# Attention with three residual buffers, variance from the two raw halves of the statistics, and another order of copies, router and loads

### What is the reference?

```python
def attention(x, w_lin):                      # x (4, 2048, 256), 16 heads of 16, 31 taps
    w = softmax((x @ w_lin.T).reshape(B, T, 16, 31))
    # out[t] of a head = sum over k of w[t, k] * x[t - 30 + k]
    ...
x = x + layernorm(attention(layernorm(x), w_lin))
y = layernorm(x)
x = x + layernorm(experts(y) + shared(y))     # 16 experts, top 2; router logits = y @ gate_w.T
```

### What was edited?

- `x2` has three buffers in place of two; the third lies in an area that also holds tiles written only later (`slots`, `share`, `ids`, ...).
- The two `bn_aggr` for each pair of tiles are gone. `bn_stats` gives mean and summed squares of the even and of the odd elements; VectorE adds them with the sign turned (`total`) and takes the difference of the means (`apart`), and GpSimd makes scale and shift of them: a square, a `tensor_scalar`, a sum, a power, a doubling and a product.
- One set of those two operations serves both the statistics of `av` and those of `x2`.
- One `reciprocal` for two tiles in place of two; `am` has its tiles in another order, four equal operations as before.
- ScalarE's step begins with the copy of turned rows, now of i - 6; the logits are copied behind the centring. TensorE has the router between the two products of a step and turns rows behind them.
- The first two loads of turned rows for the shared expert are issued by ScalarE's queue three steps later.

```diff
@@ -64,11 +64,12 @@
...
         logits = sb("logits", [P, NT, GW])
-        slots = sb("slots", [P, NT, TOPK], U32)
-        share = sb("share", [P, NT, TOPK])
-        shgate = sb("shgate", [P, NT])
-        ids = sb("ids", [P, NBK], U32)
-        block_expert = sb("block_expert", [1, NBK + 12], I32)
+        later = Area(ctx, nc, "later", 2496)
+        slots = later.put("slots", [P, NT, TOPK], U32, 0)
+        share = later.put("share", [P, NT, TOPK], F32, 512)
+        shgate = later.put("shgate", [P, NT], F32, 1024)
+        ids = later.put("ids", [P, NBK], U32, 1280)
+        block_expert = later.put("block_expert", [1, NBK + 12], I32, 1856)
         banks = ctx.enter_context(nc.psum_tensor("bank", [P, 8, 512], F32))
@@ -183,24 +184,28 @@
...
         st = sb("st", [P, 2, 2, 6])
-        mv = sb("mv", [P, 2, 2, 2])
+        total = sb("total", [P, 2, 2, 2])
+        apart = sb("apart", [P, 2, 2])
+        spread_by = sb("spread_by", [P, 2, 2])
         rstd = sb("rstd", [P, 2, 2])
...
         xbd = sb("xbd", [P, 2, CB + 1, HS + 1, NG, HC])
-        am = sb("am", [P, 2, NG, CB, 2, J])
+        am = sb("am", [P, 2, CB * NG, 2, J])
         mask = sb("mask", [P, 2, J])
...
         av = sb("av", [P, 2, 2, C])
-        st2 = sb("st2", [P, 2, 2, 6])
-        mv2 = sb("mv2", [P, 2, 4, 2])
+        st2 = sb("st2", [P, 2, 4, 6])
+        total2 = sb("total2", [P, 2, 4, 2])
+        apart2 = sb("apart2", [P, 2, 4])
+        spread_by2 = sb("spread_by2", [P, 2, 4])
         rstd2 = sb("rstd2", [P, 2, 4])
         shift2 = sb("shift2", [P, 2, 4])
-        x2 = sb("x2", [P, 2, 2, C])
-        st3 = sb("st3", [P, 2, 2, 6])
+        x2_two = sb("x2", [P, 2, 2, C])
+        x2 = (x2_two[:, 0], x2_two[:, 1], later.put("x2_third", [P, 2, C], F32, 0)[:])
         yn = sb("yn", [P, 2, 2, C])
@@ -209,17 +214,17 @@
...
         psx_pair, psl_pair, pse_pair = pb[0], (banks[:, 1:3], banks[:, 3:5]), banks[:, 5:7]
+        pso_pair = banks[:, 0:2], banks[:, 2:4]
         pso, psy = (pb[0:2], pb[2:4]), (pb[7][:, 0:C], pb[7][:, C:2 * C])
@@ -280,14 +285,14 @@
...
                 sp.wait_ge(s["x2_ok"], n * 2 + 6)
-                sp.dma_start(x2_d[bass.ds(n * 2, 2)].rearrange("t p c -> p t c"), x2[:, n % 2]).then_inc(s[f"x2_out{n % 2}"], 16)
+                sp.dma_start(x2_d[bass.ds(n * 2, 2)].rearrange("t p c -> p t c"), x2[n % 3]).then_inc(s[f"x2_out{n % 3}"], 16)
...
@@ -295,26 +300,20 @@
...
                 at(h, i - 2, store_x2)
-                if h == 1 and i == 8:
-                    sp.wait_ge(s["psl_full"], HALVES * NPR * 2 + 4)
-                    for n in range(2):
-                        sp.wait_ge(s[f"ynt_first{n}"], 32)
-                    for n in range(2):
-                        load_turned(sp, sems, turned[0], ynt_d, n)
             flow(taps_step, product_step)
             for q in range(2):
-                for name in ("x2_out", "yn_out", "ynt_out"):
+                for name in ("yn_out", "ynt_out"):
                     sp.wait_ge(s[f"{name}{q}"], HALVES * NCH * 8 - (32 if name == "ynt_out" else 0))
+            for q in range(3):
+                sp.wait_ge(s[f"x2_out{q}"], len(range(q, HALVES * NCH, 3)) * 16)
...
@@ -343,35 +343,38 @@
...
-            def scales(n, q, mv_, rstd_, shift_, k, lo, hi):
-                w = hi - lo
-                nc.gpsimd.tensor_tensor(rstd_[:, q, lo:hi], mv_[:, q, lo:hi, 1], eps[:, 0:w], ALU.add).then_inc(s[f"var{k}_ok"], 1)
-                po.wait_ge(s[f"var{k}_ok"], n * 2 + 2)
-                nc.gpsimd.tensor_tensor(rstd_[:, q, lo:hi], rstd_[:, q, lo:hi], neg_half[:, 0:w], ALU.pow).then_inc(s[f"dev{k}_ok"], 1)
+            def scales(n, q, total_, apart_, by, rstd_, shift_, k, lo, hi):
+                part = slice(lo, hi)
+                nc.gpsimd.tensor_tensor(apart_[:, q, part], apart_[:, q, part], apart_[:, q, part], ALU.mult).then_inc(s[f"var{k}_ok"], 1)
+                nc.gpsimd.tensor_scalar(by[:, q, part], total_[:, q, part, 1], -1.0 / 64, 4 * EPS, ALU.mult, ALU.add).then_inc(s[f"var{k}_ok"], 1)
+                po.wait_ge(s[f"var{k}_ok"], n * 3 + 2)
+                nc.gpsimd.tensor_tensor(by[:, q, part], by[:, q, part], apart_[:, q, part], ALU.add).then_inc(s[f"var{k}_ok"], 1)
+                po.wait_ge(s[f"var{k}_ok"], n * 3 + 3)
+                nc.gpsimd.tensor_tensor(by[:, q, part], by[:, q, part], neg_half[:, 0:hi - lo], ALU.pow).then_inc(s[f"dev{k}_ok"], 1)
                 po.wait_ge(s[f"dev{k}_ok"], n + 1)
-                nc.gpsimd.tensor_tensor(shift_[:, q, lo:hi], shift_[:, q, lo:hi], rstd_[:, q, lo:hi], ALU.mult).then_inc(s[f"norm{k}_ok"], 1)
+                nc.gpsimd.tensor_tensor(rstd_[:, q, part], by[:, q, part], by[:, q, part], ALU.add).then_inc(s[f"norm{k}_ok"], 1)
+                nc.gpsimd.tensor_tensor(shift_[:, q, part], total_[:, q, part, 0], by[:, q, part], ALU.mult).then_inc(s[f"norm{k}_ok"], 1)
...
             def scales1(n):
-                po.wait_ge(s["mv_ok"], n * 2 + 2)
-                scales(n, n % 2, mv, rstd, shift, "", 0, 2)
+                po.wait_ge(s["sum_ok"], n * 2 + 2)
+                scales(n, n % 2, total, apart, spread_by, rstd, shift, "", 0, 2)
...
             def scales23(h, i):
-                if i < NCH:
-                    po.wait_ge(s["mv2_ok"], (h * NCH + i) * 2 + 2)
-                if i >= 2:
-                    po.wait_ge(s["mv3_ok"], (h * NCH + i - 2) * 2 + 2)
-                scales(h * (NCH + 2) + i, i % 2, mv2, rstd2, shift2, 2, 0 if i < NCH else 2, 4 if i >= 2 else 2)
+                j = h * (NCH + 2) + i
+                po.wait_ge(s["sum2_ok"], j * 2 + 2)
+                if h * NCH + i >= 4:
+                    po.wait_ge(s["yn_ok"], (h * NCH + i - 4) * 2 + 6)
+                scales(j, i % 2, total2, apart2, spread_by2, rstd2, shift2, 2, 0 if i < NCH else 2, 4 if i >= 2 else 2)
...
                 po.wait_ge(s[f"xr_in{q}"], n // 2 * 16 + 16)
-                if n > 1:
-                    po.wait_ge(s[f"x2_out{q}"], n // 2 * 16)
-                    po.wait_ge(s["yn_ok"], n * 2 + 2)
+                if n > 2:
+                    po.wait_ge(s[f"x2_out{n % 3}"], n // 3 * 16)
+                    po.wait_ge(s["yn_ok"], n * 2)
                 for t in range(2):
                     po.wait_ge(s["z_ok"], n * 2 + t + 1)
-                    nc.gpsimd.tensor_tensor(x2[:, q, t], av[:, q, t], xr[:, q, t], ALU.add).then_inc(s["x2_ok"], 1)
+                    nc.gpsimd.tensor_tensor(x2[n % 3][:, t], av[:, q, t], xr[:, q, t], ALU.add).then_inc(s["x2_ok"], 1)
@@ -423,9 +426,20 @@
...
                     nc.vector.bn_stats(st[:, q, u], xt[:, q, u]).then_inc(s["st_ok"], 1)
-                for u in range(2):
-                    wait_apart(ve, s["ve_passed"], s["st_ok"], n * 2 + u + 1)
-                    nc.vector.bn_aggr(mv[:, q, u], st[:, q, u]).then_inc(s["mv_ok"], 1)
+                ve.wait_ge(s["st_ok"], n * 2 + 2)
+                joined(st, total, apart, q, slice(0, 2), "sum_ok")
+
+            def joined(st_, total_, apart_, q, part, ok):
+                nc.vector.scalar_tensor_tensor(total_[:, q, part], st_[:, q, part, 1:3], -1.0, st_[:, q, part, 4:6],
+                                               ALU.mult, ALU.subtract).then_inc(s[ok], 1)
+                nc.vector.tensor_tensor(apart_[:, q, part], st_[:, q, part, 1], st_[:, q, part, 4], ALU.subtract).then_inc(s[ok], 1)
+
+            def joined23(h, i):
+                if i < NCH:
+                    ve.wait_ge(s["st2_ok"], (h * NCH + i) * 2 + 2)
+                if i >= 2:
+                    ve.wait_ge(s["st3_ok"], (h * NCH + i - 2) * 2 + 2)
+                joined(st2, total2, apart2, i % 2, slice(0 if i < NCH else 2, 4 if i >= 2 else 2), "sum2_ok")
@@ -434,43 +448,36 @@
...
                 ve.wait_ge(s["pso_full"], n + 1)
-                for g in range(NG):
+                B = CB // 4
+                H = B * NG
+                for t in range(4):
                     nc.vector.tensor_tensor(
-                        am[:, q, g],
-                        probs[:, bass.ds(i * CB, CB), g, None, :].to_broadcast([P, CB, 2, J]),
-                        mask[:, None].to_broadcast([P, CB, 2, J]), ALU.mult).then_inc(s["am_ok"], 1)
+                        am[:, q, t * H:(t + 1) * H],
+                        probs[:, bass.ds(i * CB + t * B, B)].rearrange("p b g j -> p (b g) j")[:, :, None, :].to_broadcast([P, H, 2, J]),
+                        mask[:, None].to_broadcast([P, H, 2, J]), ALU.mult).then_inc(s["am_ok"], 1)
...
                 q = n % 2
-                for t in range(2):
-                    m = n * 2 + t
+                den = pso_pair[q][:, :, 0:NG * MW].rearrange("p t (g w) -> p t g w", g=NG)[:, :, :, SLOT_C:SLOT_C + HS]
+                ve.wait_ge(s["pso_full"], n + 3)
+                nc.vector.reciprocal(rs[:].rearrange("p t (k g) -> p t g k", g=NG), den).then_inc(s["rs_ok"], 1)
+                ve.wait_ge(s["rs_ok"], n + 1)
+                for t in range(2):
```

(82 more changed lines are left out.)

### Where does the old version spend its time?

One profiled execution on the slowest core, in us unless ns is written; L12 is line 12 of the kernel. 1 busy time (PEld: TensorE's weight loads), 2 busy tenths in 40 slices (PEclk: granted clock), 3 DMA queues, 4 the chain that ended last, 5 costly groups with the idle time before them and its releaser, 6 DMA issues.

```text
span 1018.1 us, 26583 instructions
## 1 busy us (share of the span) xinstructions
PE 911.0 (89%) x9256; PEld 811.4 (80%) x9256; DVE 825.2 (81%) x2054; ACT 526.8 (52%) x1213; POOL 559.0 (55%) x812
## 2 busy tenths in 40 slices
PE   4997688899767867889999899999999999999995
PEld 3886577788656756778888799999999888888884
DVE  4997999789798967877775588888888679888888
ACT  4893345788234544444444555555555455555552
POOL 3551565622155440058775566666664488786774
PEclk9998898899878879999999999999999999999997
DMA  5632688743268741122230565565567646655654
GB/s 172 191 105 60 178 235 251 232 132 105 69 182 254 221 162 63 52 86 81 69 123 22 115 181 177 174 185 178 172 180 154 195 145 218 212 189 177 196 167 155
DMA packets 155809, 158.16 MB, mean 155 GB/s; under 512 B 52528, under 2 KB 135600, under 8 KB 155696
## 3 DMA queue, kind: packets, MB, share of 16 engines
q1 hardware_dynamic: 120240, 97.19, 31.4%
q0 software_dynamic: 13056, 35.67, 13.1%
q10 hardware_dynamic: 22400, 23.73, 7.5%
HBM read 91.90 MB, written 64.63 MB: 154 GB/s over the span
## 4 chain that ended last, share of the span: by engine, by line
PE 44%; DVE 12%; ACT 4%; issue 1%; DMA 1%; SPq 0%; DVEq 0%; POOL 0%; POOLq 0%; ACTq 0%
PE bank L782 14%; PE bank L1245 11%; PE bank L798 8%; PE bank L1261 5%; PE bank L1230 3%; DVE hf L762 2%; PE bank L1254 1%; PE bank L1131 1%; DVE cx L1491 1%; DVE cff L1443 1%; DVE cff L1448 1%; DVE hl L768 1%; DVE cst L1452 1%; ACT hh L745 1%; ACT cff L752 1%
## 5 line engine op out<-in xcount | busy, mean ns | idle before, releaser
L837 POOL DMA_INDIRECT xg<-yn_scratch,ids x144 | 138.1, 959 | 88.8 <-PE bank L1230 69.8
L1382 POOL DMA_INDIRECT cy<-expert_rows,slots x128 | 141.8, 1107 | 57.2 <-issue 37.0
L782 PE MATMUL bank<-yh,gh 128*128 128x512 f32 x352 | 141.4, 402 | 10.9 <-DVE hf L762 10.9
L782 PE MATMUL bank<-yh,gl 128*128 128x512 f32 x352 | 140.9, 400 | 0.0
L782 PE MATMUL bank<-yl,gh 128*128 128x512 f32 x352 | 140.0, 398 | 0.0
L745 ACT ACTIVATE hh<-hf 128x512 fp32r<-128x512 f32 x96 | 60.8, 633 | 148.0 <-DVE hf L762 148.0
L939 POOL TENSOR_SCALAR in_row<-col,row_f 128x128 fp32r<-128x128 bf16 x128 | 87.7, 701 | 79.1 <-DVE row_f L1053 50.1
L661 PE MATMUL bank<-xbd,am 128*32 128x80 f32 x4096 | 101.4, 263 | 26.4 <-issue 17.0
L661 PEld LDWEIGHTS bank<-xbd,am 128*32 128x32 f32 x4096 | 89.2, 127 | 35.2 <-issue 27.9
L798 PE MATMUL bank<-dh,hh 128*128 128x256 f32 x384 | 108.1, 287 | 2.7 <-DVE hh L768 2.4
L798 PE MATMUL bank<-dl,hh 128*128 128x256 f32 x384 | 106.0, 281 | 0.0
(11 more groups left out here) (185 smaller groups left out, 2617.4 us busy)
## 6 DMA issues: line engine op xcount, KB each, us to landing
expert_rows<-yo SPq DMA_DIRECT2D x144, 128.0 KB
xbd<-xn_scratch SPq DMA_DIRECT2D x128, 72.0 KB, 2.6
xt<-x SPq DMA_DIRECT2D x32, 256.0 KB, 2.9
xn_scratch<-xn SPq DMA_DIRECT2D x64, 128.0 KB, 2.8
xr<-x SPq DMA_DIRECT2D x32, 256.0 KB, 4.2
x_scratch<-x SPq DMA_DIRECT2D x32, 256.0 KB, 4.5
yn_scratch<-yn ACTq DMA_DIRECT2D x32, 256.0 KB, 2.9
ynt_scratch<-ynt ACTq DMA_DIRECT2D x32, 256.0 KB, 3.0
```

Of the source, the lines that this page charges most:

```text
L782: ins = self.nc.tensor.matmul(self.pb[2 * k + half][:], w[:, c, col:col + P], y[:, n % 2, c, :], start=(j == 0), stop=(j == 5))
L837: return nc.gpsimd.indirect_dma_start(out=to, out_offset=None, in_=yn_d.rearrange("n p c -> (n p) c"), in_offset=bass.IndirectOffsetOnAxis ...
L1382: nc.gpsimd.indirect_dma_start(out=y[:, r, t, j], out_offset=None, in_=yg_d, in_offset=bass.IndirectOffsetOnAxis(ap=slots[:, 2 * unit + t, ...
```

### How fast was the old version?

| what | value |
|---|---|
| median of 3 runs | 1018.85 us (1018.03 to 1019.79) |
| the profiled execution, its own time | 1019.79 us |
| its span | 1018.1 us |
| TensorE, VectorE, ScalarE, GpSimd busy | 911.0, 825.2, 526.8, 559.0 us |
| mean granted TensorE clock | 0.952 |
| product steps alone, first half | about 112 to 152 us of the span |
| product steps mixed with taps | about 152 to 215 us |
| product steps alone, second half | about 270 to 385 us |

### Faster or slower?

Change in run time: +0.62%.

Six runs of each kernel: 1018.76 us before (1014.75 to 1019.79) and 1023.74 us after (1021.53 to 1027.42). The ratio is 1.0062, with a 95% interval of 1.004 to 1.0085. The change made the kernel slower, by 5 us: clear of the noise, though small. The profiled execution of the kernel after took 1023.09 us, with a span of 1021.3 us and a mean granted clock of 0.956.

What follows compares the result with a forecast made beforehand. The prediction took VectorE to bind product steps at about 5.25 us: 34 steps x 0.5 = 17 us, plus perhaps 3 from ten mixed steps, so 20 off 1018.85 gives 998.8 us, range 986 to 1011.

Steps and rivals of the forecast that it cites:

- Two limits meet at 5.77 us: Attention's product steps: a loop through GpSimd, ScalarE and the residual sum, and busy VectorE; removing only one would bring nothing.
- The third buffer takes the second normalisation out of the loop: Product steps: the normalisation of older rows (1.08 us) and the end of the residual sum's wait leave the loop.
- The scales: GpSimd's small operations in a product step, 2.05 us: two more would add some 0.5 us.
- a loop of about 4.7: Product steps: half a centring of 1.09, two sums 1.41 and the lengthened scales make about 4.7 us.
- VectorE loses 0.5 us and binds at 5.25: Product steps: four aggregations and one reciprocal go, two small operations and a short wait come; VectorE binds at about 5.25.
- Transfers are the brake on more: Attention stretches with products: transfer engines, busy 0.74, rise to 0.81 with a shorter step and limit further gain.
- The taps alone, bound by TensorE, give nothing: Taps steps running without products: TensorE bounds them, so no gain was expected there.
- TensorE's new order costs little: Attention: TensorE's new order and the moved loads cost little, since TensorE is busy only 30.21 of 40 us.
- the ten steps in which products and taps are interleaved give 3 us: Ten attention steps mixing products with taps: perhaps 3 us more gain.
- The way to the other side, at 1028 us: Some 44 steps: GpSimd's longer chain and the router awaiting ScalarE's copy each cost 0.2 us, giving 1028; slower 0.08.

### Why was the prediction wrong?

The prediction was 998.8 us (986 to 1011), faster; measured was 1023.74, slower by 0.62%. The main cause of the loss is the longer chain of GpSimd operations that the variance from raw halves needs. With the order of work of ScalarE and TensorE as it was before the change, the raw halves cost 11.8 us (1023.75 against 1011.92); with the new orders they cost 4.1 (1023.74 against 1019.65, which is level with the kernel before). With only the square and its addition left out of the changed kernel, nothing else touched, it took 1015.0. The second cause is the new orders: with the aggregated variance put back, they cost 7.7 us (1019.65 against 1011.92), and without either the kernel is 0.73% faster than before. The forecast, step by step:

- Two limits meet at 5.77 us, a loop and VectorE, and removing only one brings nothing: right on the side that was tried. With one reciprocal and two buffers (variance and orders as before) the kernel took 1019.93 us, 5.82 us a product step; with the third buffer added 1011.92 and 5.48. The third buffer without VectorE's saving was not run.
- The third buffer takes the second normalisation out of the loop: right; the residual sum waits 0.80 us for the centring now, not 2.34 for the normalisation.
- The scales (the chain of small GpSimd operations that makes scale and shift), 2.05 us, get two more and some 0.5, which makes a loop of about 4.7: this step failed. The scales last 3.18 us and the loop 5.62, which binds. Where no mask meets it such an operation adds 0.27 us, start to start, which is the 0.5 for two. But the chain, two operations longer, reaches under VectorE's masks, which start before its addition and power: the addition takes 0.68 us beside them (0.20 where the masks came late), the power 1.34 (1.02). So the two operations cost 1.1 us, not 0.5. The forecast's own terms (half a centring, the sums and 2.55 of scales) add up to 4.5, not 4.7; of the 1.1 us that the loop is above them, 0.63 is the chain, 0.26 the way from the scales to the sum (0.81 in place of 0.55), 0.17 the way from the sum over the joining to the next scales, put at nothing, and 0.05 the sum. With a chain grown by 0.5 only, the loop would have been 5.0 by these numbers (an estimate), and VectorE the limit.
- VectorE loses 0.5 us and binds at 5.25: about right for its own work, though not term by term: the one reciprocal of double size takes 0.345 us against two of 0.251 and saves 0.16, not 0.25. In the kernel without the two GpSimd operations most steps took 5.06 us, 5.17 in the mean. In the changed kernel one of the new small VectorE operations, priced at 0.17, was held by the residual sum and stood at 0.71, and the loop bound in any case. The measured step is 5.60, a gain of 0.18 in place of 0.5.
- Transfers are the brake on more: seen in one kernel. Without the two GpSimd operations the product steps alone of the second half took 73.0 us for 13, no less than with them (72.1): TensorE waited 6.9 us there for loads of rows, GpSimd 4.6.
- The taps alone, bound by TensorE, give nothing: wrong, they lose. A taps step went from 4.19 to 4.30 us, and was 4.30 or 4.31 in every kernel with all six scale operations and 4.16 to 4.19 in every kernel with four, raw halves or not. ScalarE's first normalisation waits for the scales there (5.2 us in 220 to 262, against 3.4 before), with more behind it in its list. The 26 intervals between taps steps that run alone lose 3.1 us together.
- TensorE's new order costs little, and the ten steps in which products and taps are interleaved give 3 us: the second failed step. TensorE's busy share says nothing on a chain that goes ScalarE, TensorE, ScalarE, TensorE within a step. The mixed stretch became 5.9 us longer (49.9 to 55.8); with the orders put back it was 3.5 us shorter with the raw halves and 5.2 with the aggregated variance. ScalarE's late copy of turned rows is 3.5 of these 5.2: with that copy put back at the end of the step alone, the stretch was 51.0.
- The way to the other side, at 1028 us, named both mechanisms, the longer chain and the router that waits for ScalarE's copy, and had the direction right. It spread them over 44 steps at 0.2 us each, and that is not how they came: product steps alone were 0.18 us shorter, and the loss lay in the taps, in the mixed steps and where the product steps start up. That its time lies near the measured one (1023.7) is in part luck.

Even with variance and orders put back the product step was 5.48 us, 0.30 shorter and not 0.5, and the gain some 7 us and not 20. The sizes of the two causes do not add. With the raw halves the new orders cost nothing on balance (1023.74 against 1023.75), and the timelines show a part of the reason: with the orders as before, two product steps behind a fall of TensorE's clock to half took 6.40 and 6.69 us in place of 5.6, while the changed kernel passed such a fall without a longer step. What the moved loads, the order of the `am` tiles and the third buffer do by themselves was not tried, nor the four-operation chain from raw halves with the old orders.

### What carries over to other kernels?

Price a chain of small operations on GpSimd by what VectorE does beside it, not by their lengths elsewhere: in a loop that binds, two more operations of 0.2 us cost 1.1, since the chain came to lie beside VectorE's masks. When a buffer takes one wait out of a loop, add up what is left of the loop from its own rows, and do not lengthen it in the same change. An order that suits steps running alone must be read again in the steps where another list is interleaved, for a copy put first in one step stands behind everything of the other.

### What was not expected of the hardware?

Two engines that share no data held each other. GpSimd's addition of 128 x 4 elements took 0.20 us where no mask met it and 0.68 beside VectorE's masks; VectorE's operation on 128 x 8 elements took 0.17 us alone and 0.71 beside GpSimd's sum. Both count as busy in the profile, so that VectorE at 39.52 us of 40 hid its waiting.

The stretch behind the attention is the same work in every kernel here, and it took 641.8 to 652.0 us in the nine profiled executions, a difference twice that of the change. Windows from the first product of the shared expert to the end: the kernel after, the kernel before, and the kernel with variance and orders put back (the value behind GpSimd's busy time is the granted clock, of which 1.00 is 2.4 GHz; it goes between that and half of it):

```profile
379.50:1021.30 641.80, 614.23 (x4042) 555.24 (x4040) 513.06 (x1312) 314.93 (x801) 389.24 (x442) 0.99 0.49 147
```

```profile
372.60:1018.10 645.50, 617.50 (x4042) 558.76 (x4040) 515.64 (x1314) 315.72 (x802) 391.15 (x442) 0.98 0.49 146
```

```profile
362.10:1014.10 652.00, 622.18 (x4042) 561.32 (x4040) 513.71 (x1313) 314.82 (x801) 390.64 (x439) 0.97 0.49 145
```

The same 4042 TensorE instructions were busy for 614.2, 617.5 and 622.2 us, at granted clocks of 0.99, 0.98 and 0.97: eight of the ten us between the first and the last are TensorE's. So the kernel with both put back reaches the shared expert 10.5 us before the kernel before (362.1 against 372.6), while its span is only 4.0 shorter (1014.1 against 1018.1). Whether its shorter attention is what lowers the clock there is not shown. Over the first 40 us of the shared expert the clock was 0.85 in it and 0.93 in the kernel before, but 0.78 in the kernel with two buffers, which comes there at 371.9. Stretches of single executions compare inside the attention; what a change is worth in all is read from the medians.
